# Three copies of the K/V projection moved from VectorE to ScalarE, in an attention and ternary-FFN layer on eight cores

**Profiler page.** How to read it: one execution, slowest core, us unless ns; L and a number is a source line. 1 busy time by engine, 2 the same in 40 slices (tenths; PEclk the granted TensorE clock), 3 DMA queues, 4 the chain that set the end, 5 groups by cost and what they waited for, 6 DMA issues and landing times.

```text
span 3659.0 us, 31925 instructions; the slowest of 8 cores (3622.3 to 3659.0 us)
## 1 busy us (share of the span) xinstructions
PE 1763.3 (48%) x8824; PEld 595.1 (16%) x8824; DVE 1416.6 (39%) x2757; ACT 1013.9 (28%) x1228; POOL 18.7 (1%) x54
## 2 busy tenths in 40 slices
PE   1211112222004443556577577729746863962974
PEld 0000000000001111111111111104312321421431
DVE  1453464444445554332321311144524524434352
ACT  1301301221000002457478488801201211220120
POOL 1000000000000000000000000000000000000000
PEclk8555555555556555555555555559977996986997
DMA  5445354221440000000100100033224223321522
GB/s 121 150 160 172 138 209 118 69 69 55 138 135 12 0 0 12 14 33 1 47 1 1 46 1 1 1 115 115 64 75 138 90 72 114 120 64 66 167 64 75
DMA packets 142002, 278.36 MB, mean 76 GB/s; under 512 B 8968, under 2 KB 107528, under 8 KB 135688
## 3 DMA queue, kind: packets, MB, share of 16 engines
q1 hardware_dynamic: 108280, 192.96, 16.0%
q10 hardware_dynamic: 24320, 67.12, 5.4%
q0 software_dynamic: 9232, 16.25, 2.9%
HBM read 250.61 MB, written 41.94 MB: 80 GB/s over the span
## 4 chain that ended last, share of the span: by engine, by line
PE 21%; ACT 16%; DVE 11%; DMA 7%; issue 4%; DVEq 1%; ACTq 0%; SPq 0%
PE ps_f L1095 6%; PE ps_f L1084 6%; PE ps_f L1203 5%; DMA wdbuf<-scr_d 4%; ACT PTb L733 4%; ACT PTb L737 4%; ACT PT L733 3%; ACT PT L737 3%; ACT hqT L30 2%; DVE den_sb L811 1%; DMA xo_t<-xo 1%; PE ps_sc L709 1%; DMA x1f<-scr_x 1%; PE ps_den L764 1%; DMA wubuf<-scr_u 1%
## 5 line engine op out<-in xcount | busy, mean ns | idle before, releaser
L709 PE MATMUL ps_sc<-qn,khat 32*128 32x512 bf16 (+3 forms) x1280 | 313.4, 531 | 134.7 <-ACT PT L733 48.1
L1203 PE MATMUL ps_f<-wdbuf,hqT 128*128 128x512 bf16 x1024 | 272.6, 419 | 103.5 <-DMA wdbuf<-scr_d 53.0
L1084 PE MATMUL ps_f<-wgbuf,xqT 128*128 128x512 bf16 x1024 | 248.8, 387 | 99.2 <-DMA wgbuf<-scr_g 98.4
L1095 PE MATMUL ps_f<-wubuf,xqT 128*128 128x512 bf16 x1024 | 244.8, 382 | 1.9 <-DMA wubuf<-scr_u 1.9
L745 DVE TENSOR_TENSOR PT<-PT,maskD 128x512 bf16<-128x512 bf16 x64 | 27.2, 425 | 489.0 <-ACT PT L737 489.0
L1109 DVE SCALAR_TENSOR_TENSOR hbuf<-ps_f,xsc,gate_s 128x512 f32<-128x512 f32 x128 | 96.1, 751 | 255.6 <-ACT gate_s L1103 255.6
L733 ACT ACTIVATE PT<-ps_sc,negMb 128x1024 bf16<-128x1024 f32 (+3 forms) x160 | 157.7, 986 | 121.2 <-PE ps_sc L709 108.9
L1103 ACT ACTIVATE gate_s<-ps_f,xsc 128x512 f32<-128x512 f32 x128 | 87.9, 687 | 345.6 <-PE ps_f L1095 345.5
L356 PE MATMUL ps_tr<-ident,xst 128*128 128x128 bf16 x384 | 52.2, 304 | 265.8 <-DVE xTc L29 174.8
L289 ACT ACTIVATE wqbuf_s<-wfbuf 128x1024 bf16<-128x1024 f32 (+1 forms) x48 | 91.7, 1910 | 286.4 <-DVE absacc L293 130.6
L733 ACT ACTIVATE PTb<-ps_sc,negMb 128x1024 bf16<-128x1024 f32 (+3 forms) x160 | 157.7, 986 | 35.9 <-PE ps_sc L709 24.6
(11 more groups left out here) (223 smaller groups left out, 2404.5 us busy)
## 6 DMA issues: line engine op xcount, KB each, us to landing
wgbuf<-scr_g SPq DMA_DIRECT2D x64, 512.0 KB, 4.8
wubuf<-scr_u SPq DMA_DIRECT2D x64, 512.0 KB, 7.6
wfbuf<-wgT SPq DMA_DIRECT2D x8, 2048.0 KB, 10.3
wfbuf<-wgT ACTq DMA_DIRECT2D x8, 2048.0 KB, 9.2
wfbuf<-wuT SPq DMA_DIRECT2D x8, 2048.0 KB, 13.4
wfbuf<-wuT ACTq DMA_DIRECT2D x8, 2048.0 KB, 9.9
wfbuf<-wdT SPq DMA_DIRECT2D x32, 512.0 KB, 3.6
wfbuf<-wdT ACTq DMA_DIRECT2D x32, 512.0 KB, 3.6
```

The source lines that it names most:

```text
L709: e.matmul(ps_sc[:, j * 512 + stc:j * 512 + 512], khat[32 * j:32 * j + 32, gi * T + sc * 128: gi * T + sc * 128 + 128], qn[32 * j:32 * j + 32,
L1084: P.emit(t, lambda e, c=c, i4=i4, bi=bi, gb=gb: e.matmul(ps_f[:, gb:gb + 512], xqT[:, i4 * D + c * 128:i4 * D + c * 128 + 128], wgbuf[bi][ ...
L1095: P.emit(t, lambda e, c=c, i4=i4, bi=bi, ub=ub: e.matmul(ps_f[:, ub:ub + 512], xqT[:, i4 * D + c * 128:i4 * D + c * 128 + 128], wubuf[bi][ ...
L1203: e.matmul(ps_f[:, ((2 + i4) % 4) * 512: ((2 + i4) % 4) * 512 + 512], hqT[:, i4 * INNER + io * 128: i4 * INNER + io * 128 + 128], wdbuf[bi ...
```

**Old kernel.**

- median of 3 runs: 3665.69 us (3655.2 to 3665.72)
- profiled execution: 3660.75 us, span 3659.0 us on its slowest core (core 1)
- spans of the eight cores: 3622.3 to 3659.0 us
- busy PE / VectorE (DVE) / ScalarE (ACT): 1763.3 / 1416.6 / 1013.9 us
- K/V stage, loop over c5: about 60 to 936 us on core 1

**Reference program.**

```python
def rms_norm(x, g): return g * (x / sqrt(mean(x * x, -1) + EPS))

def _L0_attn_ref(x, Wq, Wkv, Wk, Wv, Wo, q_g, k_g):   # x: (4, 4096, 1024) float32
    q = rms_norm((x @ Wq).reshape(b, t, 16, 64).transpose(0, 2, 1, 3), q_g)
    kv = x @ Wkv                                        # latent, 128 wide
    k = rms_norm((kv @ Wk).reshape(b, t, 16, 32).transpose(0, 2, 1, 3), k_g)
    v_c = (kv @ Wv).reshape(b, t, 16, 32).transpose(0, 2, 1, 3)
    scores = einsum('bhtr,bhsr->bhts', q[..., :32], k) / sqrt(64)
    probs = softmax(where(causal, -inf, scores))
    out = pad(einsum('bhts,bhsd->bhtd', probs, v_c), 32 zeros per head)
    return out @ Wo

def _weight_quant(w):
    scale = 1.0 / clip(mean(abs(w)), 1e-05)
    return clip(round(w * scale), -1.0, 1.0) / scale

x = layernorm(x + attn(x)); x = layernorm(x + ffn(x))
# ffn: w_gate, w_up, w_down, 4096 x 1024 each, all through _weight_quant,
#      the activations rounded to 8 bits per row; silu(gate) * up, then down
```

**Modification.** In each of the 32 rounds of the K/V stage three copies out of PSUM move from VectorE to ScalarE: the projected K into krbuf, the projected V into vtbuf, and the transposed V into vtok. The square of krbuf on VectorE now waits for the copy on ScalarE, the copy into krbuf waits for the read of krbuf (into krall) of the round before, and the transposes of V wait for the copy into vtok of the round before. Emission order is otherwise as it was: the weight preparation's steps are still emitted behind the copy into vtok.

```diff
--- before.py
+++ after.py
@@ -401,6 +401,8 @@
                             incs=[(cV, 1)])
                         f0_step(1)
                         mk_vread = [mk_kv, None]
+                        mk2_prev = None
+                        mk_vtok_prev = None
                         for hc in range(NHC):
                             co = hc * T + s0
                             pk = ps_b if hc % 2 == 0 else ps_a
@@ -414,13 +416,19 @@
                                 pk[:], wk_sb[:, hc * 128:(hc + 1) * 128],
                                 kvT[:, s0:s0 + 512], start=True, stop=True),
                                 waits=w1, incs=[(cT, 1)])
-                            mk_krc = P.emit(v, lambda e, pk=pk: e.tensor_copy(
-                                krbuf[:], pk[:]), waits=[(cT, mk1[1])], incs=[(cV, 1)])
+                            wkrc = [(cT, mk1[1])]
+                            if mk2_prev is not None:
+                                wkrc.append(mk2_prev)
+                            mk_krc = P.emit(s, lambda e, pk=pk: _cp(
+                                e, krbuf[:], pk[:]), waits=wkrc, incs=[(cA, 1)])
                             mk_vread[kb] = mk_krc
-                            P.emit(v, lambda e: e.tensor_mul(kr2buf[:], krbuf[:], krbuf[:]))
+                            P.emit(v, lambda e: e.tensor_mul(
+                                kr2buf[:], krbuf[:], krbuf[:]),
+                                waits=[(cA, mk_krc[1])])
                             mk2 = P.emit(v, lambda e, hc=hc: e.tensor_copy(
                                 krall[:, hc * 512:hc * 512 + 512], krbuf[:]),
                                 incs=[(cV, 1)])
+                            mk2_prev = (cV, mk2[1])
                             if HCPART < 1:
                                 continue
                             mk3 = P.emit(t, lambda e: e.matmul(
@@ -483,20 +491,25 @@
                                 pvp[:], wv_sb[:, hc * 128:(hc + 1) * 128],
                                 kvT[:, s0:s0 + 512], start=True, stop=True),
                                 waits=w9, incs=[(cT, 1)])
-                            mk10 = P.emit(v, lambda e, pvp=pvp: e.tensor_copy(
-                                vtbuf[:], pvp[:]), waits=[(cT, mk9[1])], incs=[(cV, 1)])
+                            mk10 = P.emit(s, lambda e, pvp=pvp: _cp(
+                                e, vtbuf[:], pvp[:]), waits=[(cT, mk9[1])],
+                                incs=[(cA, 1)])
                             mk_vread[vb] = mk10
                             for ss in range(4):
-                                w = [(cV, mk10[1])] if ss == 0 else []
+                                w = [mk10] if ss == 0 else []
+                                if ss == 0 and mk_vtok_prev is not None:
+                                    w.append(mk_vtok_prev)
                                 P.emit(t, lambda e, ss=ss: e.transpose(
                                     ps_vt[:, ss * 128:(ss + 1) * 128],
                                     vtbuf[:, ss * 128:(ss + 1) * 128], ident[:]),
                                     waits=w, incs=([(cT, 1)] if ss == 3 else []))
-                            P.emit(v, lambda e, c5=c5, hc=hc: e.tensor_copy(
+                            mk_vtok = P.emit(s, lambda e, c5=c5, hc=hc: _cp(
+                                e,
                                 vtok.rearrange("p (a n) -> p a n", n=512)
                                 [:, 4 * c5:4 * c5 + 4, hc * 128:hc * 128 + 128],
                                 ps_vt.rearrange("p (a n) -> p a n", n=128)),
-                                waits=[(cT, cT.v)], incs=[(cV, 1)])
+                                waits=[(cT, cT.v)], incs=[(cA, 1)])
+                            mk_vtok_prev = (cA, mk_vtok[1])
                             f0_step(2)
 
                     f0_step(200)
```

**Forecast.** It took order and latency to bound the K/V stage, one chain over PE, VectorE and ScalarE with no engine full. Delayed loads of 104 and 45 us less 29 us given back made 120 us slower: 3786 us, range 3715 to 3850 us.

**Outcome.** The kernel now needs 3.2% more time.

| | before | after |
|---|---|---|
| median (8 runs each) | 3658.88 us (3650.89 to 3665.72) | 3774.65 us (3769.62 to 3780.51) |
| ratio, 95% interval | | 1.0316 (1.0303 to 1.0329) |
| spans of the eight cores, profiled execution | 3622.3 to 3659.0 us | 3740.5 to 3771.0 us |

The change makes the kernel 116 us slower, though VectorE and ScalarE together are no busier. This is the head of the page after, for its slowest core, core 6.

A forecast was written before the change was run, and what follows sets the result against it.

The forecast's parts named there:

- The direction and the mechanism: K/V stage: odd weight tiles' loads, issued on ScalarE behind the V copies, start about when wanted; net 120 us slower, slower 0.90.
- The loads: K/V stage, odd tiles: about 14 of 16 large loads delayed, 104 us; w_down rounds 15 times 3 us, 45 us.
- The even tile's Abs: K/V stage, ScalarE: hidden behind the K chain before, it falls behind vtok, partly under the odd load; no time given.
- What the copies give back: K/V stage: krbuf copy off VectorE (0.69 us) and some overlap of V, about 0.9 us in 32 rounds, 29 us.
- The sum: K/V stage: 104 us large loads and 45 us w_down rounds, less 29 us given back; net 120 us slower.
- Unchanged stages behind: Stages behind the K/V stage: claimed to be unchanged.
- The strongest way to the other side: K/V stage: loads still hide, VectorE rid of 2.2 us in 32 rounds, 70 us gained, 3595 us; faster 0.06.

**Why the prediction was right, and which of its terms were off.**

The main cause, shown by taking it away and by making it alone: the two V copies on ScalarE wait for the end of each round, and everything behind them in ScalarE's queue, the loads of the odd weight tiles above all, starts only then. With all copies left on ScalarE and only those loads issued early, 3774.65 us became 3651.51 us; with no copy moved and only ScalarE's queue made to wait for the end of the round, the kernel before went from 3661.87 to 3825.51 us.

- **The direction and the mechanism** (a load issued right behind Exp, hidden under the rest of the round's computation of K, now issued when it is wanted): right. While w_gate is quantized the issue moved from 0.07 us after Exp's start to 10.4 us after it, and VectorE then idles for 8.95 us. The forecast of 3786 us was 11 us above the measured 3774.65 us.
- **The loads, 149 us forecast** (ten large ones at 9.2 us, four at 3 us, fifteen small ones at 3 us; 104 us large, 45 us small): measured 123 us by issuing them early. This term was too large by 26 us. The starts of the vtok copies, median of the eight cores, round by round in the kernel after and in the one with the loads early, show where: the large loads cost 83 us in all and the small ones 40 us. The four of the w_gate sum cost 28 us and the four of its quantizing 36 us, but the three of the w_up sum, nearly all priced at 9.2 us, only 12 us and the three of its quantizing 7 us. In the w_up sum the even tile's Abs of 3.62 us hides part of the load, so that the wait that is left was 4.66 us, not 9.2 us. The large loads also landed sooner once they were issued late: on core 1, from which the 9.2 us were read, in 7.6 us for w_gate and 7.9 us for w_up tiles (median), where they had taken 9.2 and 9.9 us. This is probably because they overlap less with the even tiles' loads then, which no run tests by itself. The price of a small load, 3 us, was close: ScalarE's waits for w_down tiles were mostly 2.7 to 3.3 us, and a round grew from 17.5 us (633.19 to 650.71) to 21.0 us (719.62 to 740.63).
- **The even tile's Abs** (ScalarE's pass that sums a tile's absolute values) was named as falling behind the vtok copy, but was given no time, as if it lay wholly under the odd load. It costs 33 us: that is what putting the first of a round's two weight steps (the work on one tile each) ahead of the V copies gave, once the loads were out of the way. By the same starts of the vtok copies it costs 14 us in the rounds of the w_up sum and 22 us in those of w_down, less 4 us that it lost in those of the w_gate sum, where it stood waiting for its load ahead of the V copies. Where the odd tile comes first the two Abs passes lie one behind the other after the load, so nothing hides the second.
- **What the copies give back, 29 us forecast**: 43 us measured, as the kernel with the same copies and both delays undone runs at 3618.51 us against 3661.87 us. The K copy alone gives 16 us of it.
- **The sum** came out near partly by luck: the missing Abs (33 us too little) was made up for by loads that were too dear (26 us) and by a gain taken too small (14 us). That 123 + 33 - 43 = 113 us comes near the measured 116 us is no check of its own: the three are differences of the same four times, and the 3 us are those by which the kernel before differed between its two measurements. The shares depend on the order in which they are undone, as a load and an Abs overlap. The check is the kernel before with only the wait added: it lost 164 us, and the loads, the Abs and an estimated 11 us for slower hand-offs make 167 us.
- **Unchanged stages behind** held nearly: of the 114 us by which the median span grew, 108 us had arisen by the last round of the K/V stage.
- **The strongest way to the other side** (loads stay hidden, 70 us gained, 3595 us): the loads did not stay hidden. Even with loads and Abs hidden again only 43 us were gained, since part of VectorE's freed time turned into waiting: in that run it waited 146.0 us for the Abs passes on core 6, against 109.2 us before.
- **Hand-offs between engines as the cost**, a rival that the prediction did not name, are refuted: VectorE waited 13.9 us in all for the krbuf copy, and with all three copies on ScalarE the kernel can be faster than before.

The Trainium skill, page "PSUM — Partial Sum Buffer", section "Engine vs sequencer instructions", says that "ScalarE/VectorE/GpSimdE queues are strict FIFO". The trace agrees: the issue of a load waits until the vtok copy ahead of it has started, 0.07 us before it (223.65 and 223.72 us), though the load was ready: moved ahead of the V copies, the eight such loads of w_gate were issued 0.07 to 0.42 us after the start of Exp. The page "DMA: Bandwidth & Descriptors", section "Rules for kernel authors", of the Trainium skill has as its rule for overlap to issue the DMA early and to wait on its semaphore late. By that rule the loads were in the right place before and the change undid it; the 123 us agree.

**What to carry to other kernels.**

Before work is moved to an engine with idle time, list what its queue carries behind the place where the work goes in, the issue of transfers first. A copy that takes 0.59 us but waits for the end of a chain holds back everything behind it for the length of that wait, and the engine's busy time shows nothing of it. Such work is safe at a place where all that follows in the queue waits for the same chain anyway (here the K copy), or when loads and ready work are emitted ahead of it. Work that is not ready must not be: an Abs put ahead of the V copies while its load was still under way held the copies in its turn.

**What the runs showed of the hardware that was not expected.**

- Which engine copies faster depends on the type of the source. From float32 in PSUM to bfloat16, 128x512, ScalarE took 586 ns and VectorE 692 ns; from bfloat16 in PSUM the same size took 586 ns on ScalarE and 425 ns on VectorE. So the vtok copy alone got slower by the move, by 0.16 us.
- A transfer in ScalarE's queue is held back by a copy only until the copy starts: in the kernel after, on core 6, the 19 loads right behind a vtok copy of 0.59 us were issued 0.07 to 0.13 us after its start, and the 9 behind an Abs (3.62 us for a large tile) 0.15 to 0.16 us after its start. The wait ahead of the copy costs, not its duration.
